# Reordering the seam between the base-expert stage and the tail of a four-layer kernel

**Trace summary.** How to read it: one execution, slowest core, us unless ns; L and a number is a source line. 1 busy time by engine, 2 the same in 40 slices (tenths; PEclk the granted TensorE clock), 3 DMA queues, 4 the chain that set the end, 5 groups by cost and what they waited for, 6 DMA issues and landing times.

```text
span 2208.2 us, 26186 instructions
## 1 busy us (share of the span) xinstructions
PE 1750.8 (79%) x7299; PEld 1158.6 (52%) x7332; DVE 1655.9 (75%) x2800; ACT 1124.7 (51%) x1756; POOL 628.8 (28%) x447
## 2 busy tenths in 40 slices
PE   2221899986999999997887988888887748888885
PEld 1111777765444444443776777676666524444442
DVE  6799697787789999998564546676666428888885
ACT  6788212110677777876422133434311358888871
POOL 0211222376344444444521100000000012333222
PEclk6555899998999999999998999999999769999998
DMA  5642211124799877773610022122242342222211
GB/s 163 237 143 95 87 62 55 26 35 85 212 290 247 219 179 207 199 186 98 230 37 29 1 65 91 60 76 84 63 126 70 88 114 47 49 52 54 55 39 43
DMA packets 245755, 237.47 MB, mean 108 GB/s; under 512 B 98143, under 2 KB 173550, under 8 KB 245504
## 3 DMA queue, kind: packets, MB, share of 16 engines
q1 hardware_dynamic: 225616, 202.28, 30.6%
q0 software_dynamic: 20016, 33.73, 7.8%
HBM read 250.82 MB, written 73.73 MB: 147 GB/s over the span
## 4 chain that ended last, share of the span: by engine, by line
PE 34%; DVE 31%; DMA 12%; issue 10%; ACT 8%; SPq 3%; POOL 2%; DVEq 0%; ACTq 0%; POOLq 0%
PE bank L2227 9%; PE bank L2118 5%; PE bank L2242 4%; DMA wt<-in_L_ffn_w_dram 2%; PE bank L2132 2%; PE bank L863 2%; DMA zg<-zrow,slot_token 2%; PE bank L882 1%; DVE nf L1200 1%; DVE XT L1320 1%; DVE i L698 1%; DVE wv L1339 1%; PE bank L2223 1%; DVE df L1202 1%; PE bank L2154 1%
## 5 line engine op out<-in xcount | busy, mean ns | idle before, releaser
L2227 PE MATMUL bank<-ring_all,zTs 128*128 x640 | 290.7, 597 | 4.9 <-issue 3.4
L2022 POOL DMA_INDIRECT acc<-oe,slot_token x80 | 139.9, 1749 | 232.1 <-ACT oe L1802 224.5
L2227 PEld LDWEIGHTS bank<-ring_all,zTs 128*128 128x128 f32 x640 | 115.9, 191 | 124.8 <-issue 124.6
L2242 PE MATMUL bank<-ring_all,hTs 128*128 x320 | 150.9, 594 | 1.5 <-DVE hTs L1503 1.5
L2300 PE MATMUL bank<-W0h,Zh 128*128 128x512 f32 x256 | 105.5, 412 | 23.5 <-DVE cwb L1588 11.7
L2300 PE MATMUL bank<-W1h,Zh 128*128 128x512 f32 x256 | 103.4, 404 | 24.6 <-DVE cwb L1588 14.2
L2075 PE MATMUL bank<-ident,sg 128*128 128x128 f32 x64 | 17.7, 433 | 118.3 <-DVE sg L1279 118.2
L2300 PE MATMUL bank<-W0h,Zl 128*128 128x512 f32 x256 | 103.5, 404 | 0.0
L2300 PE MATMUL bank<-W0l,Zh 128*128 128x512 f32 x256 | 102.8, 402 | 0.0
L2300 PE MATMUL bank<-W1h,Zl 128*128 128x512 f32 x256 | 101.9, 398 | 0.0
L1946 POOL TENSOR_TENSOR W0l<-raw,W0h 128x1024 fp32r<-128x1024 f32 x18 | 45.2, 2515 | 198.3 <-ACT W0h L1657 190.9
(11 more groups left out here) (402 smaller groups left out, 5231.6 us busy)
## 6 DMA issues: line engine op xcount, KB each, us to landing
ring_all<-in_L_ffn_we_dram SPq DMA_DIRECT2D x240, 512.0 KB
wt<-in_L_ffn_w_dram SPq DMA_DIRECT2D x64, 256.0 KB, 3.2
ratios<-ro SPq DMA_DIRECT2D x48, 256.0 KB, 2.8
acc<-zero SPq DMA_DIRECT2D x2, 4096.0 KB, 18.6
back<-acc SPq DMA_DIRECT2D x32, 256.0 KB
r<-ratios SPq DMA_DIRECT2D x32, 256.0 KB, 3.3
raw<-in_L_ffn_ws_dram SPq DMA_DIRECT2D x24, 256.0 KB, 3.6
ek<-fek SPq DMA_DIRECT2D x18, 256.0 KB
```

The costliest lines, as they stand in the source:

```text
L2022: g.indirect_dma_start(out=accs[t % 2], out_offset=bass.IndirectOffsetOnAxis(ap=slot_token[:, t:t + 1], axis=0), in_=oe[t % 3][:, :], in_o ...
L2227: mm = pe.matmul(hbk[1][t % 2][:, :], zTs[t % 2][:, c, :], weights(c), start=(c == 0), stop=(c == C - 1))
L2242: mm = pe.matmul(obk[1 + t % 2][:, :], hTs[t % 2][:, m, :], weights(C + m), start=(m == 0), stop=(m == 1))
```

**Old kernel.**

| what | before |
|---|---|
| median of three runs (lowest to highest) | 2215.33 us (2213.61 to 2216.09) |
| the profiled execution: its own time, its span | 2209.96 us, 2208.2 us |
| busy in the span: TensorE, VectorE, ScalarE, GpSimd | 1750.8, 1655.9, 1124.7, 628.8 us |
| last base product of layer 1 (L2300) starts | 1702.80 us |
| last addition to x of the base stage (L1638) starts | 1745.40 us |
| DMA share from 1760 to 1780 us, TensorE busy there | 0.96, 10.38 of 20 us |
| granted TensorE clock, 1780 to 1800 us and 1860 to 1900 us | 0.60 and 1.00 of full speed |

**Computes.**

```python
def cond(r, k, v, w, u, time_emb):          # r = x, k = v = fside
    ...                                     # nf, df forward sums; nb, db backward sums
    base = sigmoid(r) * (num / maximum(den, 1e-08))
    return base * (0.8 + 0.2 * tf)
x = x + ffn0(cond0(x, ...), ...)            # 16 experts, top 4
x = x + ffn1(cond1(x, ...), ...)            # shared + 128 experts mixed from 8 base pools (gate, up of 256 columns)
x = x + ffn2(cond2(x, ...), w1, b1, w2, b2) # ternary weights, activations rounded to 8 bits, gelu, hidden 2048
x = x + ffn3(cond3(x, ...), w_gate, w_up, w_down)   # block-scaled 4-bit weights, silu(gate) * up, hidden 2048
```

**Change tried.** The bias b2c is loaded in the base stage. In its last round both `base_pair`s come before `ternary`, and the last `mx_tile` comes after the first two `sum_lo`. SyncE's tail begins when the last base product (L2300) is done: four ratios, then the turns of w2T, gT and uT, then the store of the last weight row, the ratio of tile 2, and the turn of dT. ScalarE begins tile 0 when batch 0 of x is complete, GpSimd no longer waits for x, and TensorE turns tile 0 before it waits for all of x. `xcol` and `z2T` change their places in memory.

```diff
--- before.py
+++ after.py
@@ -101,6 +101,7 @@
     room = sb("room", [P, 4, NB * C], F32)
     ub = sb("ub", [P, 4, NB * C], F32)
     edge = sb("edge", [P, 3], F32)
+    b2c = sb("b2c", [P, C], F32)
     nncb = sb("nncb", [P, NB * C], F32)
     dcs = sb("dcs", [P, 4, NB * C], F32)
     abssum = sb("abssum", [P, 2, NB * C], F32)
@@ -280,12 +281,12 @@
     dT = sb("dT", [P, F // P, D], BF16)
     r2 = [sb(f"r2{u}", [P, C, P], F32) for u in range(2)]
     r3 = [sb(f"r3{u}", [P, C, P], F32) for u in range(2)]
-    b2c = sb("b2c", [P, C], F32)
-
-    z2T = sb("z2T", [P, C, P], F32)
+
     tq = sb("tq", [P, D], F32)
     qz = sb("qz", [P, D], BF16)
     qzT = sb("qzT", [P, C, P], BF16)
+    z2T = sb("z2T", [P, C, P], F32)
+    xcol = sb("xcol", [P, C, P], F32)
     hh = sb("hh", [P, F], F32)
     qh = sb("qh", [P, F], BF16)
     qhT = sb("qhT", [P, F // P, P], BF16)
@@ -307,7 +308,6 @@
     bi = [sb(f"bi{u}", [P, F // BLOCK], F32) for u in range(4)]
     magic = sb("magic", [P, 2], F32)
     warm = sb("warm", [P, 3], F32)
-    xcol = sb("xcol", [P, C, P], F32)
     assert place[0] <= aux and aux + C * F * 2 + F * 4 <= 229368, (place[0], aux)
 
 
@@ -555,9 +555,8 @@
     wide_blk = lambda t, n: t.rearrange("p (n o) -> p n o", o=1).to_broadcast([P, n, BLOCK])
     NZ, NI = D // BLOCK, F // BLOCK
 
-    def tail_sp(sp):
-        sp.wait_ge(s_x, ALLX)
-        sp.wait_ge(s_wst, 16 * 80)
+    def tail_sp(sp, last_row):
+        sp.wait_ge(s_bh, KB * T // P)
 
         def load_ratio(l, dst, i, done):
 
@@ -565,19 +564,24 @@
             src = ratios[l, b * C:(b + 1) * C, :, q * P:(q + 1) * P].rearrange("c p t -> p c t")
             sp.dma_start(dst[:, :, :], src).then_inc(done, 16)
 
-        with nc.allow_non_contiguous_dma("a bias, once"):
-            sp.dma_start(b2c[:, :], A["L2_ffn_b2"].rearrange("(c p) -> p c", p=P)).then_inc(s_small, 16)
         load_ratio(1, r2[0], 0, s_fst[0])
         load_ratio(1, r2[1], 1, s_fst[1])
         load_ratio(2, r3[0], 0, s_zst[0])
         load_ratio(2, r3[1], 1, s_zst[1])
         rows = lambda w: w.rearrange("(o q) f -> o (q f)", q=F // D)
         sp.wait_ge(s_wT, 16)
+        sp.wait_ge(s_wst, 16 * 79)
         for k, (dst, src) in enumerate([(w2T, rows(wq2)), (gT, wq_gate), (uT, wq_up), (dT, rows(wq_down))]):
+            if k == 3:
+                last_row()
+                sp.wait_ge(s_z2, 1)
+                load_ratio(1, r2[0], 2, s_fst[0])
+                sp.wait_ge(s_wst, 16 * 80)
             sp.dma_start_transpose(dst[:, :, :], src).then_inc(s_wT, 16)
-            sp.wait_ge(s_wT, 16 * (k + 2))
+            if k < 3:
+                sp.wait_ge(s_wT, 16 * (k + 2))
         for t in range(-1, NT + 3):
-            if 2 <= t + 3 < NT:
+            if 3 <= t + 3 < NT:
                 sp.wait_ge(s_z2, t + 2)
                 load_ratio(1, r2[(t + 3) % 2], t + 3, s_fst[(t + 3) % 2])
             if 2 <= t + 1 < NT:
@@ -708,8 +712,7 @@
         passes(v, body)
 
     def tail_act(act):
-        act.wait_ge(s_x, ALLX)
-        act.wait_ge(s_mg, 1)
+        act.wait_ge(s_x, 4 * (NOUT + 1))
         act.wait_ge(s_small, SMALL0 + 32)
 
         def begin(n):
@@ -726,6 +729,8 @@
             a, i, c, d, e = t + 1, t, t - 1, t - 2, t - 3
             if isinstance(t, int) and t == -1:
                 begin(0)
+                act.wait_ge(s_x, ALLX)
+                act.wait_ge(s_mg, 1)
             if "A" in stages:
                 if not (isinstance(a, int) and a == NT - 1):
                     begin(a + 1)
@@ -783,7 +788,6 @@
         passes(act, body)
 
     def tail_pool(g):
-        g.wait_ge(s_x, ALLX)
         half = slice(NI // 2, NI)
 
         def ratio_mult(n, slot):
@@ -816,7 +820,6 @@
         passes(g, body)
 
     def tail_pe(pe):
-        pe.wait_ge(s_x, ALLX)
 
         def turn(src, n, dst, idt, done):
             for k in range(n):
@@ -836,6 +839,7 @@
             more = "A" in stages and not (isinstance(a, int) and a == NT - 1)
             if isinstance(t, int) and t == -1:
                 turn_mixed(0)
+                pe.wait_ge(s_x, ALLX)
             for k in range(HC):
                 if "B" in stages:
                     if k == 0:
@@ -1167,6 +1171,8 @@
             if ntt < 2 and q < PQD:
                 base_part(q)
             elif s == 28:
+                with nc.allow_non_contiguous_dma("a bias, once"):
+                    sp.dma_start(b2c[:, :], A["L2_ffn_b2"].rearrange("(c p) -> p c", p=P)).then_inc(s_small, 16)
                 sp.wait_ge(s_wlo, PQD - 1)
                 w = A["L1_ffn_w_down"].rearrange("(m p) d -> p m d", p=P)
                 for m in range(2):
@@ -1188,9 +1194,7 @@
                 sp.wait_ge(s_wst, 16 * (done - 1))
                 sp.dma_start_transpose(w1T[:, :, :], wq1).then_inc(s_wT, 16)
                 sp.dma_start(b1b[:, :], A["L2_ffn_b1"].rearrange("(o f) -> o f", o=1).to_broadcast([P, F])).then_inc(s_small, 16)
-        if pending is not None:
-            mx_store(pending, done)
-        tail_sp(sp)
+        tail_sp(sp, lambda: mx_store(pending, done))
 
 
     def lay_forward(v, l, i, ek, ekv, which, n_out=nf, d_out=df):
@@ -1598,11 +1602,14 @@
             lay, turn = s // 3, s % 3 if s < 24 else None
             ls, l, i, m = 16 + LAYS_EXP + lay, 2 + lay % 2, 12 + lay // 2, 28 + lay // 2
             base_pair(2 * s)
+            if s == 4 * KB - 1:
+                base_pair(2 * s + 1)
             ternary(s, 32 + done, done, 0 if s < 16 else 1)
             done += 1
             if turn == 1:
                 lay_backward(v, ls, l, i, 0)
-            base_pair(2 * s + 1)
+            if s < 4 * KB - 1:
+                base_pair(2 * s + 1)
             if turn == 0:
                 v.wait_ge(s_ktl[0], 48 * (14 + lay // 2 + 1))
                 v.wait_ge(s_den, ls)
@@ -1616,7 +1623,7 @@
             elif turn == 2:
                 at_least(v, s_rst, 16 * (LAYS_EXP + lay))
                 ratio_dve(v, ls, i, euk, ad, ro[:, :])
-            if s in MX_BASE:
+            if s in MX_BASE and s < 4 * KB - 1:
                 mx_tile(32 + done, done, wt)
                 done += 1
 
@@ -1628,6 +1635,7 @@
 
         sum_lo(0)
         sum_lo(1)
+        mx_tile(32 + done, done, wt)
         for tt in range(4):
             if tt:
                 if tt + 1 < 4:
```

**Outcome.** Change in run time: -1.6%.

The changed kernel took 2180.34 us (median of four runs, 2175.47 to 2182.74), the kernel before 2214.47 us beside it (2211.18 to 2216.09). The ratio is 0.9842, with a 95% interval of 0.9824 to 0.986: 34 us or 1.6% less, clear of the noise. Forecast were 26.6 us less. The profiled execution took 2179.97 us with a span of 2178.3 us, 29.9 us less than the span before.

What follows compares the result with a forecast made beforehand. The seam was taken as bound by order, not by an engine's work, with TensorE's waits on the path; 7.5 + 6.8 + 12.3 = 26.6 us less gave 2188.7 us, range 2180 to 2198.

Steps and rivals of the forecast that it cites:

- Base stage: products 7.5 us earlier through VectorE's new order: End of the base stage: with both pairs right behind the weight row, down products begin near 1711.5, about 7.5 us earlier.
- the last weight row runs under the products: End of the base stage: VectorE's last weight row runs under the down products; no cost was set for it.
- Tile 0: an idle gap of about 6.8 us goes: Fill of the tail: sigmoid and ratio done under the products remove TensorE's idle time before tile 0's turn, about 6.8 us.
- Tile 2: 12.3 us of waiting for its ratio go: Fill of the tail: turns begin near 1713, the ratio lands near 1749, wanted near 1768, so 12.3 us of waiting go.
- the three early turns: SyncE's weight turns at the seam: begin near 1713, when the last ternary row is stored, and end near 1744.
- The steady tail is not touched, so the end should move by all of it: Tail behind the fill: unchanged, so the end moves by the whole sum, 7.5 + 6.8 + 12.3 = 26.6 us.
- The way to the other side: the turns hold the last weight row's load: Base stage: early turns hold that load some 30 us, the stage ends near 1770, about 2219 us; chance of slower 0.02.

**Why the prediction was right in direction and too small.**

The main cause of the 34 us, and half of them, is that the ratio of tile 2 no longer comes behind weight turns that begin late. With SyncE's new order of transfers alone the kernel took 17.5 us less (timed ratio 0.9908); with tile 2's ratio merely moved behind one late turn instead of four, 12.9 us less (0.9929). These and the differences below count from a row of the base stage ahead of all that was changed, up to the end.

- *Base stage: products 7.5 us earlier through VectorE's new order.* Right. They began 7.64 us earlier, and with this order alone the kernel took 8.8 us less (0.9948). That the last weight row runs under the products was put at no cost; it held their second group by 0.92 us.
- *Tile 0: an idle gap of about 6.8 us goes.* The gap of 6.76 us went. But it pays only where tile 2's ratio does not then come later than its turn: with the early begin of tile 0 alone the kernel took 2.9 us less (0.9989, within noise), because the wait for tile 2's ratio grew from 12.30 to 18.12 us. The forecast added this term without that condition; in the full change the condition is met.
- *Tile 2: 12.3 us of waiting for its ratio go.* Right: the turn stands without idle time, and the ratio was used 12.9 us ahead of it (1754.28 and 1767.17). The forecast had the three early turns take some 31 us; they took 12.9, 9.9 and 11.5, some 34, and the margin covered it.
- *"The steady tail is not touched, so the end should move by all of it": the sum of 26.6 us.* Here the step failed. From the first addition of the tail to the end both executions take 408.47 us, so the tail is indeed untouched; but the sum held only waits and took TensorE's work between them as fixed. It is not: 6.8 us more came, because the same matmuls ran faster by more than the 0.92 us that the last weight row cost. The first 24 down products took 5.57 us instead of 8.04, the 15 products of tile 0's first product 4.00 instead of 5.34, and from tile 2's turn to the first addition 2.66 us passed instead of 5.02. In this last stretch the granted clock rose from 0.56 to 1.00 of full speed, that is from near the 1.2 GHz level to 2.4 GHz, since TensorE had not stood idle for 12.3 us ahead of it: in all eight kernels that were run the stretch took 2.66 us without such a wait (four kernels) and 5.0 to 5.1 behind one of 5.58 to 18.12 us (the other four). The kernel before with extra products in the same waits, and the same transfers under them, had a granted clock of 1.00 instead of 0.76 from 1760 to 1771 us and reached the second product in 24.47 us behind tile 0's turn (before 26.29, changed kernel 24.54). The down products ran slowly with hardly a transfer beside them (DMA share 0.02, granted clock 0.62) and fast beside the first weight turn (1.05 and 1.00). So in these stretches it is the clock and not the transfers. For the stretch behind tile 2's turn only the wait is shown as the cause: extra products that ended 5.58 us ahead of the ratio left it at a granted clock of 0.52 and brought nothing. The Trainium skill, TensorE: Matmul & The Clock Gate, "Part 1: The HAM clock gate", says that the gate passes half or all of the clock's pulses, depending on how busy the engine has been. This case's rows agree: a down product of 512 columns follows the one before by 0.43 us in the kernel before, where TensorE had just stood idle for 4.56 us, and by 0.23 us in the changed kernel, where the products follow the turns of the sums without that wait.
- *The range, 2180 to 2198 us.* It lay too high: the measured median, 2180.34 us, is at its lower edge. With the 6.8 us in the sum it would have been 26.7 + 6.8 = 33.5 us, about 2181.
- *The way to the other side: the turns hold the last weight row's load.* It did not happen. That load was issued at 1713.59, ahead of the first turn at 1716.27, and VectorE used it at 1716.58. The price that was set on this way, about 2219 us, is also a little off by its own figures: a base stage that ends near 1770 turns tile 0 some 18 us later than 1752.12, and with 12.3 us gained that makes some 5.6 us longer, about 2221.

**What to carry to other kernels.**

When a wait of TensorE goes, price the matmuls behind it too: look up the granted clock in the windows on both sides of the wait, and take their durations from a stretch where the clock is full (here 6.8 us on top of 26.7). Ask of each wait that goes which wait comes next on the same path: a gap of 6.8 us ahead of tile 0 brought only 2.9 while tile 2 waited for a transfer that began hardly earlier. A small load that stands behind long transfers in a queue can be moved alone; 256 KB moved ahead of three turns brought 12.9 of the 33.5 us, and the next small load behind them is then the next to look at.

**What the runs showed of the hardware.**

- A weight turn by DMA (2048 x 512 in two bytes, 2.1 MB) took 9.8 to 10.0 us in the kernel before where no other load ran beside it, some 210 to 214 GB/s. Its issue lasted 7.7 to 7.9 us there (7.2 to 10.7 over all runs), and SyncE issued nothing else meanwhile: in the changed kernel dT is issued at 1752.43 for 7.73 us and the next ratio at 1760.20, ahead of dT's landing 9.9 us behind its issue. The issue of a plain load of 256 KB, a ratio, lasted some 0.52 us (median). The Trainium skill, DMA: Bandwidth & Descriptors, "Latency and other measured facts", has 261 GB/s for a transpose with a non-contiguous middle dimension, measured on one kernel, and some 350 to 400 GB/s for a contiguous one; the measurement here is lower than either and decides.
- The clock does not follow each idle stretch at once. In the changed kernel four two-byte turns of 128 columns behind 4.06 us of idle time still took 0.38 us (1745.01; 0.60 in the kernel before, behind 3.86 us), and the eight four-byte turns that followed after another 0.69 us took 1.98 us, where eight take 0.89 us at a granted clock of 1.00 (tile 2's turn). So the rows behind a wait have to be read one by one.

```profile
1745.01 0.38 PE L826 MATMUL bank<-identb,qz 128*128 128x128 bf16 x4 [4.06 <-ACT qz L764]
1746.08 1.12 PE L826 MATMUL bank<-ident,z2T 128*128 128x128 f32 x4 [0.69 <-ACT qzT L776]
```

- Stages that are the same in all kernels put the mark anywhere between 1698.12 and 1707.77 us in eight profiled executions. A difference of spans below some 10 us says little without such a mark.
